# Additions of a two-stage fp32 kernel moved from GpSimd to VectorE, and the weight sums loaded in another order

### What is the reference?

```python
def _L0_cond_ref(x, adapter_ids, weight):
    w = weight[adapter_ids]
    return jnp.einsum('bsi,boi->bso', x, w)

def _L0_ffn_ref(x, lora_A, lora_B, W, bias, lora_weights):
    ...
    h = jnp.einsum('bsd,nrd->nbsr', x, lora_A)
    coef = (SCALE * lora_weights)[:, None, None]
    lora_out = jnp.einsum('nbsr,nor->bso', h, lora_B * coef)
    base = jnp.einsum('bsd,od->bso', x, W) + bias
    return base + lora_out

x = x + _L0_ffn_ref(_L0_cond_ref(x, itok_B_0_15, L0_cond_weight), L0_ffn_lora_A, L0_ffn_lora_B, L0_ffn_W, L0_ffn_bias, L0_ffn_lora_weights)
```

### What was edited?

GpSimd makes no addition of the second stage; VectorE adds the bias (add_bias) and the shared products (add_rows) in its own step, the splits of a step stand together, and the order of the seven products becomes A11, A12, S2, S4, S1, S3, A22. VectorE adds the bias of pair 0 before it turns pair 0. TensorE computes the first four products of pairs 0 and 1 before the last three of either. In the first stage GpSimd asks for a piece of weff before the piece before it is stored, into a buffer of its own, and VectorE and ScalarE handle pieces at other places of the loop of four slots. The sums T1, T3 and T4 are loaded by two DMAs (1,536 bytes a run) instead of six (512 bytes a run), comb_hi on SyncE's queue and comb_lo on ScalarE's.

```diff
-    T1, T2, T3, T4 = range(4)
-    A11, A12, S2, S1, S3, S4, A22 = range(7)
+    T2, T1, T3, T4 = range(4)
+    A11, A12, S2, S4, S1, S3, A22 = range(7)
...
-        piece_raw = nc.alloc_sbuf_tensor_at("piece_raw", [P, 2, SEG], f32, offset=piece_at)
+        piece_raw = nc.alloc_sbuf_tensor_at("piece_raw", [P, 2, SEG], f32, offset=piece_at + 3 * BLOCK_BYTES)
...
+        THREE = 3 * P
+
+        def beside(held, other):
+
+            return held[:, bass.ds(other, 1), 0:PIECES * THREE // (KT * P), :, :].rearrange("p a c t m -> p (a c t m)").rearrange(
+                "p (g f) -> p g f", f=THREE)
+
+        def done_at(p, i):
+
+            if isinstance(p, int) and p < 2:
+                return ((1, 2, 3, 4, 9, 10, 11), (5, 6, 7, 8, 12, 13, 14))[p][i]
+            return p * OPS + (i + 1)
...
             sp.wait_ge(tile_done, SLOTS)
-            for i in (T1, T3, T4):
-                for comb, held in ((comb_hi, w_hi), (comb_lo, w_lo)):
-                    at = T_AT[i] // P
-                    load_comb(i, held[:, bass.ds(other, 1), at // KT:at // KT + 2, :, :].rearrange("p a c t m -> p (a c t) m"),
-                              comb[:, :, i * P:(i + 1) * P].rearrange("g p f -> p g f"))
+            sp.dma_start(beside(w_hi, other).bitcast(f32), comb_hi[:, :, P:HALF].rearrange("g p f -> p g f")).then_inc(other_combs, 16)
...
+            pool.nop().then_inc(piece_free, 1)
             for b in range(RING):
                 load_x(2 * RING + b, b)
-            load_piece(0)
+                if b == 0:
+                    load_piece(0)
             with pool.Fori(3, SLOTS // RING) as g:
-                for b in range(RING):
-                    load_x(RING * g + b, b)
+                load_x(RING * g, 0)
+                load_x(RING * g + 1, 1)
+                pool.wait_ge(piece_turned, g * 2 - 4)
+                load_piece(pool.snap(g - 2))
+                load_x(RING * g + 2, 2)
                 store_piece(pool.snap(g - 3))
+                load_x(RING * g + 3, 3)
                 pool.wait_ge(piece_stored, g * 32 - 64)
-                load_piece(pool.snap(g - 2))
+                pool.nop().then_inc(piece_free, 1)
             store_piece(PIECES - 1)
-            pool.wait_ge(bias_loaded, 16)
-
-            def add_bias(p, q):
...
-            add_first(PAIRS - 1, 1)
-            add_second(PAIRS - 1, 1)
-
+            pool.wait_ge(piece_stored, 32 * PIECES)
+            pool.nop().then_inc(piece_free, 1)
...
-            for i in (S4, A22):
+            other = act.snap((entry(act, n_ranks, 0, EXPERTS) + 1) % 2)
+            act.wait_ge(piece_free, PIECES + 1)
+            act.dma_start(beside(w_lo, other).bitcast(f32), comb_lo[:, :, P:HALF].rearrange("g p f -> p g f")).then_inc(other_combs, 16)
+            for i in (S3, A22):
                 round_op(0, 0, i)
...
             def piece_step(i, u):
-                if u == 1:
+                if u == 0:
                     turn_piece(i)
-                elif u == 3:
+                elif u == 1:
                     split_piece(i)
...
-            def out_step(p, q, loads, last=False):
+            def add_rows(q, i, m, half):
+                rows = out_rows[q][:, m, half * HALF:(half + 1) * HALF]
+                tt(rows, rows, common[q][i][:, :], ALU.add).then_inc(common_added, 1)
+
+            def add_bias(q):
+                for m in range(2):
+                    tt(out_rows[q][:, m, :], out_rows[q][:, m, :], bias_sb[:, :], ALU.add).then_inc(rest_biased, 1)
+
+            def out_step(p, q, loads, rests, last=False):
                 if not last:
                     wait_y(1 - q, loads)
                     turn_pair(p + 1, 1 - q)
...
-                take(p, q, A12, 0, 0, 1)
-                split(A11, A12)
+                dve.wait_ge(rest_biased, p * 2 + 2)
+                take(p, q, A12, 0, 0)
+                dve.wait_ge(taken, p * TAKES + 1)
+                dve.wait_ge(common_copied, p + 1)
+                add_rows(q, 0, 0, 0)
+                split(*range(OPS))
                 take_common(p, q, S2, 0)
-                split(S2, S1)
-                dve.wait_ge(rest_biased, p * 2 + 2)
+                take(p, q, S4, 0, 1)
+                dve.wait_ge(taken, p * TAKES + 3)
+                add_rows(q, 1, 0, 1)
                 take(p, q, S1, 0, 1, 2)
                 take(p, q, S1, 1, 1)
-                split(S3)
+                if not last:
+                    dve.wait_ge(rest_loaded[1 - q], rests)
+                    add_bias(1 - q)
                 take_common(p, q, S3, 1)
-                split(S4, A22)
-                take(p, q, S4, 0, 1, 0, 3)
-                take(p, q, A22, 1, 0, 4)
-
+                dve.wait_ge(taken, p * TAKES + 6)
+                add_rows(q, 2, 1, 0)
+                add_rows(q, 2, 1, 1)
+                take(p, q, A22, 1, 0, 3)
+
+            dve.wait_ge(bias_loaded, 16)
+            dve.wait_ge(rest_loaded[0], 64)
+            add_bias(0)
             wait_y(0, 16 * 2 * QUADS)
             turn_pair(0, 0)
...
-            pair_products(0, 0)
-            pair_products(1, 1)
+            for ops in (range(S1), range(S1, OPS)):
+                for p in range(2):
+                    pair_products(p, p, ops)
```

More of the change, by code:

```diff
@@ L234, in grouped_adaln_ffn_kernel @@
         piece_stored = sem("piece_stored")
-        comb_loaded = [sem(f"comb_loaded{i}") for i in range(4)]
+        piece_free = sem("piece_free")
+        first_comb = sem("first_comb")
+        other_combs = sem("other_combs")
         y_turned = sem("y_turned")
@@ L246, in grouped_adaln_ffn_kernel @@
         route_steps = []
-        T_AT = {T1: 0, T3: 2 * D, T4: 4 * D}
+        THREE = 3 * P
[6 more added lines that the diff above has]
+            return p * OPS + (i + 1)
         FOLD_BANK = [3, 0, 1, 2, 3, 1, 2, 3]
@@ L328, in load_rest @@
                                  x[bass.ds(samples[s], 1)].rearrange("a (j m) n -> (a j) m n", m=2)).then_inc(rest_loaded[q], 16)
-            def load_comb(i, dst, src):
-                sp.dma_start(dst.bitcast(f32), src).then_inc(comb_loaded[i], 16)
             def load_next_expert(slot):
@@ L378, in _ @@
             sp.wait_ge(w_ready, ranks * CHUNKS + CHUNKS)
-            sp.wait_ge(piece_stored, 32 * PIECES)
+            sp.wait_ge(piece_free, PIECES + 1)
             for comb, held in ((comb_hi, w_hi), (comb_lo, w_lo)):
                 for c in range(CHUNKS // 2):
-                    load_comb(T2, held[:, bass.ds(par, 1), CHUNKS // 2 + c, 0:KH, :].rearrange("p a t m -> p (a t) m"),
-                              comb[c * 4:(c + 1) * 4, :, T2 * P:(T2 + 1) * P].rearrange("g p f -> p g f"))
+                    sp.dma_start(held[:, bass.ds(par, 1), CHUNKS // 2 + c, 0:KH, :].rearrange("p a t m -> p (a t) m").bitcast(f32),
+                                 comb[c * 4:(c + 1) * 4, :, T2 * P:(T2 + 1) * P].rearrange("g p f -> p g f")).then_inc(first_comb, 16)
             load_rest(0, 0)
@@ L644, in _ @@
                     slot = g * RING + u
+                    if u == 1:
+                        round_piece(g - 1)
                     round_x(slot + (1 + AHEAD), u)
-                    if u == 2:
-                        round_piece(g - 1)
                     move_and_round(slot, u, g)
@@ L650, in _ @@
                 if slot > FLEX:
+                    if slot == FLEX + 2:
+                        round_piece(FLEX // RING - 1)
                     round_x(slot + AHEAD, (slot + AHEAD) % RING)
-                    if slot == FLEX + AHEAD:
-                        round_piece(FLEX // RING - 1)
                     round_next_expert(slot)
@@ L658, in _ @@
                     slot = g * RING + u
+                    if u == 2:
+                        round_piece(g - 1)
                     round_x(slot + AHEAD, (u + AHEAD) % RING)
-                    if u == AHEAD:
-                        round_piece(g - 1)
                     round_next_expert(slot)
@@ L669, in round_op @@
                         act.wait_ge(common_added, p * ADDS + {A11: 1 - 2 * ADDS, S2: -ADDS}[i])
-                elif p == 0 and i in (S4, A22):
+                elif p == 0 and i in (S3, A22):
                     act.wait_ge(tile_done, SLOTS)
@@ L682, in _ @@
                 if u == RING - 1:
-                    for i in (A11, A12, S2, S1, S3):
+                    for i in (A11, A12, S2, S4, S1):
                         round_op(0, 0, i)
                 move_y(slot, u, slot // RING)
-            for i in (S4, A22):
+            other = act.snap((entry(act, n_ranks, 0, EXPERTS) + 1) % 2)
+            act.wait_ge(piece_free, PIECES + 1)
+            act.dma_start(beside(w_lo, other).bitcast(f32), comb_lo[:, :, P:HALF].rearrange("g p f -> p g f")).then_inc(other_combs, 16)
+            for i in (S3, A22):
                 round_op(0, 0, i)
             def copy_common(p, q):
-                act.wait_ge(product, p * OPS + 1)
+                act.wait_ge(product, done_at(p, A11))
```

(29 more changed lines are left out.)

### What does the profiler show before the change?

How to read it: one execution, slowest core, us unless ns; L and a number is a source line. 1 busy time by engine, 2 the same in 40 slices (tenths; PEclk the granted TensorE clock), 3 DMA queues, 4 the chain that set the end, 5 groups by cost and what they waited for, 6 DMA issues and landing times.

```text
span 1631.4 us, 33034 instructions
## 1 busy us (share of the span) xinstructions
PE 1442.6 (88%) x5882; PEld 1132.7 (69%) x5883; DVE 1187.6 (73%) x1580; ACT 480.6 (29%) x681; POOL 733.9 (45%) x875
## 2 busy tenths in 40 slices
PE   8999899998979997967994989899888889988886
PEld 5887677787758885855873867677667667766664
DVE  8865776666778666468863688778877877897775
ACT  5343443333444334234430112211221121122211
POOL 4365343543444453535201454455445544554554
PEclk9999899999989998988997999999999899999898
DMA  8876765656667565467749545544555555555454
GB/s 270 271 221 191 212 189 162 208 174 195 201 192 235 151 198 191 148 191 236 218 150 269 133 127 143 145 125 123 144 137 128 132 144 136 125 128 144 127 129 100
DMA packets 185582, 279.01 MB, mean 171 GB/s; under 512 B 33344, under 2 KB 153664, under 8 KB 177344
## 3 DMA queue, kind: packets, MB, share of 16 engines
q1 hardware_dynamic: 141328, 146.88, 34.7%
q10 hardware_dynamic: 19184, 73.41, 14.5%
q0 software_dynamic: 25024, 58.24, 12.0%
HBM read 194.51 MB, written 83.89 MB: 171 GB/s over the span
## 4 chain that ended last, share of the span: by engine, by line
issue 32%; DVE 18%; SPq 16%; DMA 13%; POOL 9%; ACT 3%; DVEq 2%; POOLq 2%; ACTq 2%; PE 0%
SPq L317 10%; DVE w_lo L806 6%; DMA out_dram<-rows_by 4%; POOL rows_by L491 4%; DMA comb_lo<-piece_lo 4%; POOL rows_by L496 3%; DVE rows_by L741 3%; SPq L258 3%; ACT w_hi L540 2%; DMA x_raws<-y_scr 2%; DVE x_turn L837 2%; DVE block L952 2%; DMA piece_raw<-weff 2%; POOL x_raws L270 2%; SPq L327 2%
## 5 line engine op out<-in xcount | busy, mean ns | idle before, releaser
L270 POOL DMA_DIRECT2D x_raws<-in_x_dram x560 | 299.2, 534 | 339.3 <-issue 161.7
L496 POOL TENSOR_TENSOR rows_by<-rows_by,common 128x512 f32<-128x512 f32 x128 | 199.7, 1570 | 331.2 <-DVE common L988 187.0
L1199 PE MATMUL ps<-w_hi,op_hi 128*128 x896 | 261.5, 416 | 61.4 <-ACT op_hi L675 39.1
L1083 PE MATMUL ps<-w_hi,x_both 128*128 (+1 forms) x976 | 260.4, 410 | 55.4 <-ACT x_both L548 16.3
L969 DVE TENSOR_TENSOR op_lo<-block,op_hi 128x512 fp32r<-128x512 f32 x224 | 293.8, 1347 | 3.6 <-ACT op_hi L675 3.6
L1204 PE MATMUL ps<-w_hi,op_lo 128*128 x896 | 256.3, 409 | 33.7 <-DVE op_lo L969 33.7
L1083 PEld LDWEIGHTS ps<-w_hi,x_both 128*128 128x128 f32 x976 | 190.3, 196 | 107.3 <-issue 60.1
L1201 PE MATMUL ps<-w_lo,op_hi 128*128 x896 | 258.0, 411 | 0.0
L1199 PEld LDWEIGHTS ps<-w_hi,op_hi 128*128 128x128 f32 x896 | 174.5, 197 | 112.4 <-issue 71.6
L1087 PE MATMUL ps<-w_hi,x_both 128*128 (+1 forms) x976 | 248.4, 396 | 0.0
L1090 PE MATMUL ps<-w_lo,x_both 128*128 (+1 forms) x976 | 247.5, 395 | 0.0
(11 more groups left out here) (123 smaller groups left out, 943.3 us busy)
## 6 DMA issues: line engine op xcount, KB each, us to landing
w_place<-in_L_cond_weight_dram SPq DMA_DIRECT2D x480, 128.0 KB, 4.0
y_scr<-rows_by ACTq DMA_DIRECT2D x72, 512.0 KB, 4.6
x_raws<-in_x_dram POOLq DMA_DIRECT2D x560, 64.0 KB, 3.3
x_raws<-y_scr SPq DMA_DIRECT2D x512, 64.0 KB, 2.3
rows_by<-in_x_dram SPq DMA_DIRECT2D x128, 256.0 KB, 4.5
out_dram<-rows_by ACTq DMA_DIRECT2D x128, 256.0 KB, 4.1
weff<-fold_sb POOLq DMA_DIRECT2D x8, 512.0 KB, 11.5
piece_raw<-weff POOLq DMA_DIRECT2D x64, 64.0 KB, 2.3
```

The lines of the kernel that those rows point to most:

```text
L270: eng.dma_start(x_raw[b][BLK * q:BLK * (q + 1), 2 * h:2 * h + 2, :], rows[:, :, q * SEG:(q + 1) * SEG]).then_inc(loaded, 16)
L496: nc.gpsimd.tensor_tensor(rows, rows, common[q][i][:, :], ALU.add).then_inc(common_added, 1)
L1083: mm(ps[b][:, cols], x_hi[b][:, t, :], hi[t], start=t == 0, stop=False)
L1199: mm(bank[i], op_hi[q][i][:, t, :], hi[t], start=t == 0, stop=False)
```

### How fast was the old version?

| what | value |
|---|---|
| median of 3 runs | 1631.93 us (1629.86 to 1632.0) |
| the profiled execution | 1633.21 us, its span 1631.4 us |
| PE busy / DVE busy / POOL busy | 1442.6 (88%) / 1187.6 (73%) / 733.9 us (45%) |
| granted clock of TensorE | 0.95 of full |
| 1000 to 1600 us, busy per 100 us | PE 85 to 90, DVE 77 to 82, POOL 47 to 52 |
| addition of 128x1024 on VectorE (L806, first stage) | 1196 ns |
| addition of 128x1024 on GpSimd (L491) | 2699 ns |
| addition of 128x512 on GpSimd (L496) | 1570 ns |
| addition of 128x512 on VectorE out of PSUM (L979) | 681 ns |
| TensorE waits for rounded x in the first stage (L1083 <- L548) | 16.3 us |
| second stage begins | 848.8 us |

### Faster or slower?

Faster: a run takes 5.1% less time than it did.

The changed kernel took 1547.94 us (median of 4 runs, 1546.92 to 1549.1) against 1630.89 us for the kernel before: a ratio of 0.949 (95% interval 0.948 to 0.951), 83 us less. I had forecast 1613 us (range 1588 to 1634).

The account below looks back on a forecast made before the run. The prediction took VectorE together with the loads of y to bound the second stage's loop. From 1631 us, 19 us less there, 3 us lost between the stages and 3 us won in the first gave 1613 us, range 1588 to 1634.

Parts of the forecast that it names:

- What the first stage could give: First stage: the pieces cost TensorE at most 16.3 us of waits for rounded x; 3 us counted as won.
- VectorE's step falls from 20.3 to 19.1 us: Second stage: without GpSimd's additions, cheaper splits and no GpSimd wait outweigh VectorE's added additions, from about 20.3 to 19.1 us.
- My own terms: VectorE's second-stage step: splits save 5.2 us, the wait for GpSimd 1.2 us; six added additions cost 4.9 us.
- the slow sums: VectorE's second-stage step: some of the time of slow sums goes with GpSimd's additions; no figure given.
- The step of the loop falls by 0.6 us, from 23.1 to 22.5 us: Second stage: the loop through VectorE, output store and y loads shortens 0.6 us a step, 19 us over 31 steps.
- The leg that I called untouched: Second stage: output store and y loads, the loop's part outside one VectorE step, stay at 25.9 us per two steps.
- VectorE's wait for the bias between the stages costs 3 us: Between the stages: VectorE waits for the bias before turning pair 0; products needing no sums fill the gap, 3 us lost.
- The other side: Second stage and its start: VectorE keeps 20.3 us, late turning of pair 0 costs 10 us: 1642 us; slower had 0.12.

### Why was the prediction wrong, and where it was right?

The main cause of the outcome is the early asking for the pieces, in the first stage. In the kernel before, GpSimd asked for a piece of weff only when the sums of the piece before were stored in DRAM, since both shared a buffer. VectorE, in its fixed order, stood 127.2 us in front of such loads, and everything that it makes for TensorE (turned and split x tiles, split expert weights) stood behind it. TensorE ended the first stage at 777.8 instead of 849.0 us, which is 71 of the 85 us that the profiled span became shorter. With the piece asked for one step ahead into its own buffer, and nothing else changed but the places of GpSimd's loads and stores that this moves, the kernel took 1552.65 us instead of 1629.32; with the whole first-stage part undone in the changed kernel it took 1618.48 us instead of 1547.94.

- **What the first stage could give: the step that failed.** I said that the pieces cost TensorE at most 16.3 us, its waits for rounded x, and counted 3 us. 71.2 us came: the stage ended at 777.8 instead of 849.0 us. The 16.3 us is one row, and a stall of VectorE reached TensorE by many. From 100 to 848 us the kernel before shows TensorE's idle time divided among seven pairs of line and releaser:

```profile
PE ps L1083 <- ACT x_both L548: 16.3, 2, 12.1
PE ps L1083 <- ACT w_hi L540: 13.4, 3, 7.5
PE ps L1083 <- issue: 12.7, 5, 7.9
PE ps L1083 <- ACT rows_by L574: 12.2, 1, 12.2
PE ps L1111 <- DVE x_both L844: 11.2, 1, 11.2
PE ps L1125 <- DVE x_both L844: 2.9, 1, 2.9
PE ps L1125 <- issue: 1.8, 1, 1.8
```

  They sum to 70.5 us. The same view of the changed kernel, 100 to 777 us, sums to 12.3 us, 58 us less:

```profile
PE ps L1080 <- ACT x_both L522: 4.7, 3, 2.1
PE ps L1080 <- issue: 3.9, 1, 3.9
PE ps L1122 <- DVE x_both L821: 3.7, 1, 3.7
```

  That nearly all of this idle time hung on the late pieces is shown by the kernel with the early asking alone, where 7.4 us of it were left. The other 13 us are busy time: after a long wait TensorE's first matmuls ran at a lower granted clock. In the kernel before, eight matmuls after such a wait took 3.78 us, with a granted clock of 0.50 in that stretch (the 1.2 GHz level); eight at a granted clock of 1.00 took 2.03 us:

```profile
189.68 3.78 PE L1083 MATMUL ps<-w_hi,x_both 128*128 x8 [7.90 <-issue]
```

  So the figure to start from was TensorE's whole idle time in the stage, with the slow matmuls behind the waits on top (58 + 13 = 71 us), and the row that tells the cause belongs to VectorE (piece_turn, 127.2 us), which I had not looked for. The page of the kernel before hinted at it too: the chain that ended last had the store of the sums (comb_lo) with 4% and the load of the pieces with 2% of the span, 6% of 1631 us or about 98 us.
- **VectorE's step falls from 20.3 to 19.1 us: right mechanism, and a slip in the sum.** From the first transpose to the last addition a step of the changed kernel takes 18.85 us. The split took 683 ns instead of 1367, which paid for the additions that came over. My own terms (5.2 and 1.2 us less, 4.9 us more) give 18.8 us and not 19.1, and the slow sums, which I named without a figure, fell by another 0.55 us (from 861 and 1063 ns to 692 and 683). That the total came out close is in part luck: the splits saved 4.8 us (7 x 684 ns) and not 5.2, since I had set the time per split in a chain (0.62 us) against the mean duration of one (1.37 us). By the terms as written, 18.8 us, the loop would have come to 22.35 us a step. (Seven products of 2.83 us are 19.8 us, where I wrote 19.9; nothing hangs on it.)
- **The step of the loop falls by 0.6 us, from 23.1 to 22.5 us: right mechanism, the fall nearly right, both levels misread.** Between first transposes 24 steps apart a step took 23.5 us before (1005.50 to 1570.14 us), and 23.0 us in the changed kernel (1005.22 to 1510.75 us, 22 steps). I had divided 600 us by the 26 groups of transposes that begin in them, and 600 us hold 25.5 steps. The fall is 0.55 us a step, but the last 30 steps together brought 12.7 us, where I had counted 19 for 31: at their start VectorE idled 8.89 us ahead of its first transposes, and 1.88 us in the kernel before. The loop through the output store and the loads of y still closes the step, as forecast: VectorE waits 4.1 us a step for these loads. The leg that I called untouched (the store and the loads) grew by about half a microsecond: two steps less VectorE's work are 2 x 23.0 - 18.85 = 27.1 us, and were 47.1 - 20.5 = 26.6 us in the kernel before (two neighbouring steps of VectorE there took 19.1 and 21.9 us). SyncE's issuing of those loads shows it, 16 at a time, in the changed kernel:

```profile
942.20 14.47 SPq L330 DMA_DIRECT2D x_raws<-y_scr  x16
...
964.02 13.41 SPq L330 DMA_DIRECT2D x_raws<-y_scr  x16
...
988.07 14.63 SPq L330 DMA_DIRECT2D x_raws<-y_scr  x16
...
1009.74 13.41 SPq L330 DMA_DIRECT2D x_raws<-y_scr  x16
```

  Nearly every second one takes 0.7 to 2 us longer, and the mean from 930 us on is 14.1 us; in the kernel before it was 13.4 us. It is 13.4 us too in both kernels that changed the first stage alone, and 14.0 us in the one with the first-stage part undone, so the slower issues come with the other part of the change. What in it slows them was not tried.
- **VectorE's wait for the bias between the stages costs 3 us: small as forecast, but with the other sign.** In all, the stretch took 80.6 us instead of 81.6. VectorE stood 40.2 us in front of the bias, and TensorE 25.9 us until its first operand. Both rows, of the changed kernel's timeline:

```profile
799.75 2.36 DVE L978 TENSOR_TENSOR rows_by<-rows_by,bias_sb 128x1024 f32<-128x1024 f32 x2 [40.23 <-DMA bias_sb<-in_L_ffn_bias_dram]
```

```profile
803.71 2.07 PE L1193 MATMUL ps<-w_hi,op_hi 128*128 x4 [25.93 <-ACT op_hi L649]
```

  But from there TensorE ran almost without a gap up to 867 us, since four products of both pairs need no late sums and the last three found theirs loaded. In the kernel before, three waits of TensorE in that stretch (11.48, 8.54 and 2.31 us) had come to nearly as much.
- **The other side** (VectorE keeps its step of 20.3 us, and the late turning costs 10 us: 1642 us) did not come: VectorE's step took 18.85 us, and the stretch between the stages became 1 us shorter.

The part of the change outside the first stage, for which I wrote most of the prediction, brought 11 us alone, 5 us short of the 16 us (19 - 3) that I had forecast for it. The first-stage part, which I dismissed in one sentence, brought 67.5 us alone.

On the split: the Trainium skill says in "SBUF — State Buffer", section "Who interferes with whom", that a VectorE instruction with two SBUF inputs contends with a GpSimd instruction that reads SBUF, and that one with at most one SBUF input, outside the 2-port modes, does not. The traces agree on both: the split, with two SBUF inputs, went from 1367 to 683 ns when GpSimd stopped adding, and the addition out of PSUM, with one, stayed at 681 to 683 ns.

### What carries over to other kernels?

Estimate what a stage can give from TensorE's whole idle time in it, summed over every line and releaser, and not from the one row that names the suspected tile: one stalled engine shows up under many names. Add what the matmuls lose at a lower granted clock behind the waits (13 us here, beside 58 us of idle time). Then look for the longest waits of the engines ahead of TensorE, also where they are far from fully busy (VectorE was busy 69% of the first stage here): an engine that works in fixed order and waits for a side job's load stalls the main job behind it. A load that waits for a store only because both use one buffer is worth a buffer of its own; and moving the consumer earlier without moving the request earlier makes it worse (69 us here).

### What did the runs show that I had not expected?

- The same move of the piece work to earlier places cost 9 us where the piece was asked for early (1561.82 against 1552.65 us) and 69 us where it was asked for late (1698.5 against 1629.32 us).
- After 25.93 us of idleness TensorE's first four matmuls took 2.07 us; four such matmuls later in the same stretch took 1.09 to 1.12 us. The granted clock was 0.50 from 803.7 to 807.5 us and 1.00 from 809 to 818 us, the levels of 1.2 and 2.4 GHz, so such a gap cost TensorE twice. The gaps of the first stage did the same: busy time for the same work fell by 13 us when they went.
- The two loads of the sums T1, T3 and T4, of 3 MB each, landed 14.4 and 19.2 us after their issue, on two queues; the six of 1 MB had stood one after the other on one queue for about 20 us of issuing.
